# A macaron transformer block on one core: loads by first use, the first weight split on VectorE, the inverse deviation spread by transposing a broadcast column, and stores zeroed in a norm block

## The chip, the cores and the metric

The kernel runs on one core of a Trainium2 chip. The metric is the device time of one execution in microseconds (us). Each execution is one launch; the input tensors lie in device memory at its start and the output is there at its end.

## What is computed

The input x is 4 x 512 x 128 in float32 (four batches of 512 tokens). The reference, cut to what matters:

```python
def ffn_stack(x):                        # twice, with the same weights
    for i in range(6):
        # local attention, 16 heads of 64, window 32 (looks one window back)
        qkv = shift(x) @ Wqkv[i]         # 128 -> 3 x 1024
        q = rotary(l2norm(q) * q_scale[i]); k = rotary(l2norm(k) * k_scale[i])
        x = softmax(8 * q k^T, masked) v @ Wo[i] + x
        # gated feed-forward, 128 -> 2 x 341 -> 128
        xs = shift(x)
        xn = (xs - mean) / sqrt(var + 1e-5) * g[i] + b[i]
        a, gate = split(xn @ W1[i] + b1[i])
        x = (a * gelu(gate)) @ W2[i] + b2[i] + x
    return x

x = x + 0.5 * ffn_stack(layernorm(x))
x = x + sigmoid_attention(layernorm(x))  # 16 heads of 8 over all 512 tokens
x = x + 0.5 * ffn_stack(layernorm(x))
```

## The kernel before

All engines run programs written out by hand; every dependence is a semaphore wait, and nothing is reordered by a scheduler. The program is a row of blocks. At the end of a block all five engines meet, so the slowest of them ends it:

1. a first block (L327): loads, constants, 20 TensorE transposes that bring the tokens and the four 128 x 128 weights of the sigmoid attention into the layout feature x token;
2. `norm_block(False, True, ...)` (L391): the first layer norm, with `first_high` (ScalarE) and `first_low` (GpSimd) hung behind the norm's own work;
3. `stack(0)`: six layers of local attention and feed-forward over four batches; a layer's batch is four tiles of 128 tokens. Work is pipelined: while tile T is projected, T-1 is scored and T-2 is multiplied with the values; the feed-forward of a batch follows up to two batches behind. The order on each queue is that of the function `step`;
4. `norm_block(True, True)`, `global_attention()`, `norm_block(False, True)`, `stack(1)`, `norm_block(True, False)` and a last block that turns the result and stores it.

In a **norm block** TensorE multiplies with a matrix of 1/128 (means, L452), VectorE subtracts (L413), ScalarE squares (L435), TensorE sums the squares into one column of 128 values per tile (L457), and GpSimd raises the 128 x 16 variances to the power -0.5 (L442, tile `rall`). This is one value per token, standing in partitions; the multiply needs it along the free dimension and the same in all partitions. Before the change VectorE multiplies the unit matrix `ident` with each column (L419, four operations of 128 x 512 into `sq`), and TensorE multiplies a matrix of ones with that (L462), which leaves the row in all partitions of PSUM. VectorE then multiplies (L426).

The feed-forward in a stack does the same per batch: `f_rstd` (power, L1208) and `f_diag` (L1213, tile `diag`) on GpSimd in the step s == 3, and `f_rep` (L728, PSUM tile `fa`) on TensorE in the step s == 0 of the next batch, between the values' matmuls of one tile and its scores. VectorE's `f_scale` (L1087) reads it.

**Weights.** Wqkv is multiplied by 64 and split into two float16 parts, high and low. For layer 0 that is done in the first norm block: ScalarE scales `w_stage` in place (L304, four pieces), casts it to `w_hi` (L316, six pieces), and GpSimd subtracts (L322, six pieces into `w_lo`). GpSimd also multiplies the rotary tables with the layer's scales (L309). Later layers are split inside the stack (L910, L1197) and kept in device memory.

**Loads.** SP issues all of them. In the first block it first increments 62 semaphores by their credits (values that stand for work before the first tile), then issues 31 DMAs. TensorE and VectorE wait until ten of them have landed (`loaded` at 160).

**Stores.** The sigmoid attention wants three buffers zeroed (`zero_stores`, L477 to L481), two of them in `arena` and `w_stage`, which the stack uses too. GpSimd does that at the end of its program in `stack(0)`.

## Time and profile before

| | |
|---|---|
| median of 3 runs | 3652.7 us (3648.79 to 3658.39) |
| the profiled execution | 3656.53 us |
| its span, first to last instruction | 3654.8 us |
| mean granted clock of TensorE | 0.961 of 2.4 GHz |
| instructions | 147212 |
| two stacks | about 51 to 1706 us and 1970 to 3644 us |
| sigmoid attention | about 1727 to 1951 us |

The profile is of one execution, recorded by the hardware. A row names a line of the kernel, an engine, an operation, what it writes and reads, and how often. PE is TensorE's matmul and PEld its weight load, DVE is VectorE, ACT ScalarE, POOL GpSimd, SP the engine that issues DMAs. A float32 matmul that is no transpose shows as two records (two passes) with a weight load each; a transpose shows as one. The last bracket of a timeline row tells how long the engine had been idle and what released it; "issue" is time in which it waited for nothing that the profile shows.

### The profile page before, as it was taken

What the parts mean: (1) busy time and instruction counts of PE and PEld (TensorE: products, weight loads), DVE (VectorE), ACT (ScalarE), POOL (GpSimd) and SP (SyncE); (2) the same over time, 40 slices, a digit from 0 to 9 for tenths busy, and PEclk for the clock granted to TensorE, in tenths of its full rate; (3) what the DMA queues carried; (4) which work ended last, traced back from release to release, by engine and by line L of the source; (5) the groups of instructions that cost most, each with busy time, mean ns of one, the idle gap of its engine ahead of it and who ended that gap; (6) DMA issues with size and microseconds to landing.
All of it is one profiled execution on the core that took longest, in us unless ns stands there. A gap on an engine that the chain in (4) does not pass through costs nothing. (4 is left out here: it accounts for less than half of the span.)

```text
span 3654.8 us, 147212 instructions
## 1 busy us (share of the span) xinstructions
PE 3287.4 (90%) x61692; PEld 2149.2 (59%) x61692; DVE 2817.2 (77%) x4178; ACT 2230.3 (61%) x3970; POOL 2340.6 (64%) x2167
## 2 busy tenths in 40 slices
PE   5899999999999999996897899989999999999996
PEld 2566666666666666663223566666666666666664
DVE  4788888887887888882344788877877788888883
ACT  3566676765665666662774566665666566666663
POOL 4677787776776777772003677666666667777761
PEclk8999999999999999997998899999999999999997
DMA  3234334334334333320001233323323333333321
GB/s 118 74 92 112 87 92 117 86 85 115 80 87 112 82 91 97 84 72 18 21 1 31 69 77 93 81 72 92 79 74 92 76 77 94 86 78 96 82 73 32
DMA packets 216859, 289.96 MB, mean 79 GB/s; under 512 B 61068, under 2 KB 105864, under 8 KB 215304
## 3 DMA queue, kind: packets, MB, share of 16 engines
q1 hardware_dynamic: 216200, 280.54, 29.8%
q8 instruction: 491, 8.04, 0.9%
q14 instruction: 168, 1.38, 0.1%
HBM read 43.43 MB, written 10.49 MB: 15 GB/s over the span
## 5 line engine op out<-in xcount | busy, mean ns | idle before, releaser
L1166 POOL TENSOR_TENSOR rot<-t 128x512 f32<-128x512 f32 x768 | 975.1, 1273 | 309.4 <-DVE t L1025 289.7
L1172 POOL TENSOR_TENSOR qkn<-rot,rn 128x512 f32<-128x512 f32 x768 | 793.1, 1043 | 174.7 <-DVE rn L1048 174.7
L1024 DVE TENSOR_TENSOR t<-duo,table 128x512 f32<-128x512 f32 x768 | 526.5, 686 | 156.0 <-ACT sq L854 144.4
L1178 POOL TENSOR_TENSOR prob<-prob,rsum 128x512 f32<-128x512 f32 x192 | 297.0, 1547 | 417.7 <-DVE rsum L1067 417.0
L1025 DVE TENSOR_TENSOR t<-duo,table 128x512 f32<-128x512 f32 x768 | 522.4, 680 | 0.0
L693 PE MATMUL sv_all<-pT,arena 64*64 64x32 f32 x24576 | 419.7, 221 | 82.8 <-issue 82.7
L625 PE MATMUL duo<-w_pair,in_hi 128*128 128x512 f16 x1152 | 452.1, 392 | 34.6 <-POOL in_lo L1193 15.7
L860 ACT ACTIVATE arena<-duo 128x512 f32<-128x512 f32 x384 | 226.8, 591 | 403.5 <-PE duo L627 400.5
L854 ACT ACTIVATE sq<-duo 128x512 f32<-128x512 f32 x768 | 443.7, 600 | 39.9 <-PE duo L627 38.5
L649 PE MATMUL duo<-ident,qkn 128*128 128x128 f32 x3072 | 456.6, 280 | 9.0 <-issue 6.9
L1031 DVE TENSOR_REDUCE n<-sq 128x16 f32<-128x1024 f32 x384 | 464.3, 1209 | 0.0
L693 PEld LDWEIGHTS sv_all<-pT,arena 64*64 64x64 f32 x24576 | 392.0, 136 | 120.9 <-issue 120.6
L626 PE MATMUL duo<-w_pair,in_hi 128*128 128x512 f16 x1152 | 449.8, 390 | 5.1 <-issue 5.1
L627 PE MATMUL duo<-w_pair,in_lo 128*128 128x512 f16 x1152 | 449.3, 390 | 4.9 <-issue 4.9
L649 PEld LDWEIGHTS duo<-ident,qkn 128*128 128x128 f32 x3072 | 370.3, 143 | 125.5 <-issue 41.2
L887 ACT ACTIVATE oT<-sv_all 128x512 f32<-128x512 f32 x384 | 208.4, 594 | 280.7 <-PE sv_all L693 280.7
L666 PE MATMUL sv_all<-kT,qT 64*32 64x64 f32 x24576 | 305.3, 228 | 78.4 <-issue 78.2
L707 PE MATMUL ps<-oT,wo_sb 128*128 128x256 f32 x1536 | 364.8, 380 | 0.8 <-issue 0.8
L666 PEld LDWEIGHTS sv_all<-kT,qT 64*32 64x32 f32 x24576 | 263.0, 106 | 173.6 <-issue 173.3
L880 ACT ACTIVATE pT<-duo 128x512 f32<-128x512 f32 x384 | 212.9, 597 | 228.2 <-PE duo L679 227.5
L1055 DVE TENSOR_REDUCE smax<-sv_all 128x16 f32<-128x1024 f32 x192 | 234.2, 1220 | 134.7 <-PE sv_all L666 134.2
L707 PEld LDWEIGHTS ps<-oT,wo_sb 128*128 128x128 f32 x1536 | 286.0, 191 | 48.1 <-issue 4.8
(125 smaller groups left out, 5002.8 us busy)
## 6 DMA issues: line engine op xcount, KB each, us to landing
arena<-arena SPq DMA_DIRECT2D x1152, 128.0 KB, 2.4
arena<-arena SPq DMA_DIRECT2D x768, 64.0 KB, 2.0
w_pair<-w_split SPq DMA_DIRECT2D x44, 256.0 KB, 4.2
w_stage<-in_L_ffn_Wqkv SPq DMA_DIRECT2D x6, 1536.0 KB, 8.6
w_split<-split SPq DMA_DIRECT2D x30, 256.0 KB, 2.6
wo_sb<-in_L_ffn_Wo SPq DMA_DIRECT2D x12, 512.0 KB, 4.2
xsh<-xs SPq DMA_DIRECT2D x48, 128.0 KB, 2.5
f_in<-xs SPq DMA_DIRECT2D x48, 128.0 KB, 2.2
```

Of the source, the lines that this page charges most:

```text
L625: pe.matmul(dst, in_hi[:, q, cols], wcols(w_hi), start=True, stop=False)
L626: pe.matmul(dst, in_hi[:, q, cols], wcols(w_lo), start=False, stop=False)
L627: return pe.matmul(dst, in_lo[:, q, cols], wcols(w_hi), start=False, stop=True)
L649: last = pe.transpose(tr[c % 2][:, i * P:(i + 1) * P], qkn[:, 0, c, i * P:(i + 1) * P], ident[:, :])
L666: last = pe.matmul(sv[par][w * WIN:(w + 1) * WIN, pair * KEYS:(pair + 1) * KEYS], qT[r, p, pair, w * WIN:(w + 1) * WIN], kT[r, p, pair, w ...
L693: last = pe.matmul(sv[half_of][par * DH:(par + 1) * DH, j * P + w * WIN:j * P + (w + 1) * WIN], vw[r, v, w, j * P + par * DH:j * P + (par ...
L707: last = pe.matmul(fa[:, 0:2 * P], wo_sb[:, c, :], oT[:, c, cols], start=c == 0, stop=c == PAIRS - 1)
L1024: dve.tensor_tensor(t1[:, b, :].rearrange("p (h d) -> p h d", d=DH), src, cos, ALU.mult)
L1025: dve.tensor_tensor(t2[:, b, :].rearrange("p (h k d) -> p h k d", k=2, d=hd), halves, sin, ALU.mult).then_inc(dve_rot, 1)
L1031: dve.tensor_reduce(n2[:, 2 * h:2 * h + 2, :], sq[:, 2 * h:2 * h + 2, :].rearrange("p c (h d) -> p (c h) d", d=DH), axis=AX.X, op=ALU.add) ...
L1166: pool.tensor_tensor(rot[:, c, :], t1[:, c % 2, :], t2[:, c % 2, :], ALU.add).then_inc(pool_add, 1)
L1172: pool.tensor_tensor(qkn[:, 0, c, :].rearrange("p (h d) -> p h d", d=DH), rot[:, c, :].rearrange("p (h d) -> p h d", d=DH), rn[:, c, :].un ...
```

## The change

- The 62 credit increments move from SP to GpSimd, behind its memsets. The first block's SP part keeps seven DMAs: `ident`, the tokens, four attention weights, and Wqkv of layer 0. The other 24 (mask, rotary tables, scales, `slot`, `sel`, output and feed-forward weights) are issued by SP in the first norm block. TensorE and VectorE wait for the first two only; TensorE waits for the four weights ahead of turning them; `sel` and `slot` are waited for in the sigmoid attention.
- The first split: ScalarE casts with the factor 64 directly, without the scaling pass; VectorE computes 64 w - high (one operation of two inputs, six pieces) in the norm block, between its variance and its multiplies, and casts the mask there. GpSimd keeps the four tables.
- The inverse deviation: TensorE transposes a column of `rall` (or `rstd`) that is broadcast to 128 x 128, one transpose per tile, straight into PSUM. The operations L419, L462, L1213 and L728 are gone, and the tile `diag`.
- `zero_stores` runs at the start of GpSimd's part of the second norm block.

The core of the diff:

```diff
-        diag = sb("diag", [P, TILES, P])
...
         def first_high(act):
-            for i in range(4):
-                scale_w(act, 0, i)
+            act.wait_ge(w_loaded, (0 + 2) * 16)
             for c in range(6):
-                act.wait_ge(act_wst, layer_done(0, 3, 4))
-                act.activation(w_hi[:, c * CH:(c + 1) * CH], w_stage[:, c * CH:(c + 1) * CH], ACT.Copy).then_inc(act_whi, 1)
-
-        def first_low(pool):
-            scale_table(pool, 0, 0)
+                act.activation(w_hi[:, c * CH:(c + 1) * CH], w_stage[:, c * CH:(c + 1) * CH], ACT.Copy,
+                               scale=W_SCALE).then_inc(act_whi, 1)
+
+        def first_low(dve):
             for c in range(6):
-                pool.wait_ge(act_whi, layer_done(0, c, 6))
-                pool.tensor_tensor(w_lo[:, c * CH:(c + 1) * CH], w_stage[:, c * CH:(c + 1) * CH],
-                                   w_hi[:, c * CH:(c + 1) * CH], ALU.subtract).then_inc(pool_wlo, 1)
-            for s in range(1, TILES):
+                dve.wait_ge(act_whi, layer_done(0, c, 6))
+                dve.scalar_tensor_tensor(w_lo[:, c * CH:(c + 1) * CH], w_stage[:, c * CH:(c + 1) * CH], W_SCALE,
+                                         w_hi[:, c * CH:(c + 1) * CH], ALU.mult, ALU.subtract).then_inc(w_low, 1)
+            dve.wait_ge(loaded, 32)
+            dve.tensor_copy(maskb[:, :, :], maskf[:, :, :]).then_inc(const_ready, 1)
+
+        def first_tables(pool):
+            pool.wait_ge(loaded, 32)
+            for s in range(TILES):
                 scale_table(pool, 0, s)
+
+        def first_loads(sp):
+            sp.dma_start(maskf[:, :, :], mask_in).then_inc(loaded, 16)
+            sp.dma_start(rope[:, :, :, :], rope_in.rearrange("(t p) k d -> p t k d", p=P)).then_inc(loaded, 16)
+            load_scales(sp, 0)
+            sp.dma_start(slot[:, :], slot_in).then_inc(g_loaded, 16)
+            sp.dma_start(sel[:, :, :, :], sel_in).then_inc(g_loaded, 16)
+            load_out_weights(sp, 0)
+            load_ffn_weights(sp, 0)
...
             def _(sp):
-                for s, credit in credits.values():
-                    if credit:
-                        sp.sem_inc(s, credit)
...
                 pool.memset(f_in[:, 0:1], 0.0).then_inc(const_ready, 1)
+                for s, credit in credits.values():
+                    if credit:
+                        pool.sem_inc(s, credit)
...
             def _(pe):
-                pe.wait_ge(loaded, 160)
+                pe.wait_ge(x_loaded, 32)
...
                 pe.wait_ge(init_act, 3)
+                pe.wait_ge(gw_loaded, 64)
...
-                    dve.wait_ge(ln_pool, k_norm + 1)
-                    for b in range(BATCHES):
-                        dve.tensor_tensor(sq[:, b, :].rearrange("p (t c) -> p t c", t=TILES),
-                                          ident[:, :].unsqueeze(1).broadcast_to([P, TILES, P]),
-                                          rall[:, b, :].unsqueeze(2).broadcast_to([P, TILES, P]),
-                                          ALU.mult).then_inc(ln_dve, 1)
+                    if then_dve is not None:
+                        then_dve(dve)
...
+                    if first_pool is not None:
+                        first_pool(pool)
                     pool.wait_ge(ln_dve, dve_n * k_norm + BATCHES + 1)
...
+                    pe.wait_ge(ln_pool, k_norm + 1)
                     for b in range(BATCHES):
-                        pe.wait_ge(ln_dve, dve_n * k_norm + BATCHES + 2 + b)
-                        pe.matmul(ps[b][:, :], ones_w[:, :], sq[:, b, :], start=True, stop=True).then_inc(ln_pe, 1)
+                        for i in range(TILES):
+                            last = pe.transpose(ps[b][:, i * P:(i + 1) * P], rall[:, b, i:i + 1].broadcast_to([P, P]), ident[:, :])
+                        last.then_inc(ln_pe, 1)
...
-                    pe.wait_ge(pool_diag, batch_done(B))
-                    pe.matmul(fa[:, :], ones_w[:, :], diag[:, :, :].rearrange("p t c -> p (t c)"),
-                              start=True, stop=True).then_inc(pe_rep, 1)
+                    pe.wait_ge(pool_rstd, batch_done(B))
+                    for i in range(TILES):
+                        last = pe.transpose(fa[:, i * P:(i + 1) * P], rstd[:, i:i + 1].broadcast_to([P, P]), ident[:, :])
+                    last.then_inc(pe_rep, 1)
...
-                    if s == 3 and f1:
-                        f_diag(B - 1)
...
-                if half == 0:
-                    pool.wait_ge(pe_pv, tile_done(B_LAST * TILES + TILES - 1))
-                    zero_stores(pool)
...
-        norm_block(False, True, first_high, first_low)
+        norm_block(False, True, loads=first_loads, then_act=first_high, then_dve=first_low, then_pool=first_tables)
         stack(0)
-        norm_block(True, True)
+        norm_block(True, True, first_pool=zero_stores)
```

The order in which SP issues, before, from its first instruction to the end of the first norm block (names are destination<-source, sizes are partitions x elements; L327 and L1277 are the ends of blocks):

```order
L333 DMA ident<-const_ident 128x128
L334 DMA arena<-in_L_attn_x 128x16x128
...
L336 DMA hid<-in_L_attn_Wo 128x128
L337 DMA maskf<-const_mask 128x128
L338 DMA rope<-const_rope 128x4x256
L339 DMA slot<-const_slot 128x2
L340 DMA sel<-const_sel 128x1024
L273 DMA w_stage<-in_L_ffn_Wqkv 128x3072
L279 DMA qks<-in_L_ffn_q_scale 128x64
...
L294 DMA vec<-in_L_ffn_b 128x1
L327 UNCONDITIONAL_BRANCH
L1277 UNCONDITIONAL_BRANCH
```

and in the change (L338 ends the first block, L403 the norm block):

```order
L341 DMA ident<-const_ident 128x128
L342 DMA arena<-in_L_attn_x 128x16x128
...
L344 DMA hid<-in_L_attn_Wo 128x128
L272 DMA w_stage<-in_L_ffn_Wqkv 128x3072
L338 UNCONDITIONAL_BRANCH
L432 UNCONDITIONAL_BRANCH
L330 DMA maskf<-const_mask 128x128
L331 DMA rope<-const_rope 128x4x256
L278 DMA qks<-in_L_ffn_q_scale 128x64
...
L293 DMA vec<-in_L_ffn_b 128x1
L403 UNCONDITIONAL_BRANCH
```

The mask, the tables and all that followed now stand behind the first block's end. What VectorE does in the first norm block from its subtractions on, before:

```order
L413 TENSOR_TENSOR xs<-resid,duo 128x512 x4
L415 TENSOR_SCALAR vall<-sv_all 128x16
L419 TENSOR_TENSOR sq<-ident,rall 128x512 x4
L426 TENSOR_TENSOR xs<-xs,duo 128x512 x4
L399 UNCONDITIONAL_BRANCH
```

GpSimd in the same block, before (L399 ends it):

```order
L442 TENSOR_TENSOR rall<-vall,half_neg 128x16
L309 TENSOR_TENSOR table<-rope,qks 128x256
L322 TENSOR_TENSOR w_pair<-w_stage,w_pair 128x512 x6
L309 TENSOR_TENSOR table<-rope,qks 128x256 x3
L399 UNCONDITIONAL_BRANCH
```

VectorE there in the change (L403 ends the block):

```order
L419 TENSOR_SCALAR vall<-sv_all 128x16
L319 SCALAR_TENSOR_TENSOR w_pair<-w_stage,w_pair 128x512 x6
L322 CAST maskb<-maskf 128x128
L426 TENSOR_TENSOR xs<-xs,duo 128x512 x4
L403 UNCONDITIONAL_BRANCH
```

and GpSimd:

```order
L447 TENSOR_TENSOR rall<-vall,half_neg 128x16
L308 TENSOR_TENSOR table<-rope,qks 128x256 x4
L403 UNCONDITIONAL_BRANCH
```

The six operations on `w_pair` left GpSimd and stand on VectorE ahead of its last multiplies. TensorE in the step s == 0 of a batch in a stack, around `f_rep`, before:

```order
L649 MATMUL duo<-ident,qkn 128x128 x4
L693 MATMUL sv_all<-pT,arena 64x32 x64
L649 MATMUL duo<-ident,qkn 128x128 x4
L728 MATMUL ps<-diag,ones_w 128x512
L625 MATMUL duo<-w_pair,in_hi 128x512
L626 MATMUL duo<-w_pair,in_hi 128x512
L627 MATMUL duo<-w_pair,in_lo 128x512
L659 MATMUL sv_all<-maskb,identb 128x512 x2
L666 MATMUL sv_all<-kT,qT 32x64 x64
```

and in the change:

```order
L656 MATMUL duo<-ident,qkn 128x128 x4
L700 MATMUL sv_all<-pT,arena 64x32 x64
L656 MATMUL duo<-ident,qkn 128x128 x4
L736 MATMUL ps<-ident,rstd 128x128 x4
L632 MATMUL duo<-w_pair,in_hi 128x512
L633 MATMUL duo<-w_pair,in_hi 128x512
L634 MATMUL duo<-w_pair,in_lo 128x512
L666 MATMUL sv_all<-maskb,identb 128x512 x2
L673 MATMUL sv_all<-kT,qT 32x64 x64
```

One matmul of 512 columns (two records in the trace) became four transposes of 128; its place in the queue is the same.

## Rows read from the trace of the kernel before

**Rows 1.** Stretches of one layer each: us, busy per engine, PEclk, DMA share, GB/s
```profile
1244.66:1503.85 259.19, 243.66 (x5049) 167.96 (x5048) 227.10 (x337) 171.31 (x314) 196.15 (x184) 1.00 0.36 92
...
2640.91:2917.96 277.05, 254.36 (x5050) 172.89 (x5049) 220.50 (x337) 168.18 (x308) 189.50 (x177) 0.96 0.32 81
...
sum 2664.47, PE 2482.10 PEld 1703.36 DVE 2246.10 ACT 1708.87 POOL 1930.20; mean PE 248.21 PEld 170.34 DVE 224.61 ACT 170.89 POOL 193.02
```

**Rows 2.** The page, part 1: busy us, share of the span, instructions
```profile
PE 3287.4 (90%) x61692; PEld 2149.2 (59%) x61692; DVE 2817.2 (77%) x4178; ACT 2230.3 (61%) x3970; POOL 2340.6 (64%) x2167
```

**Rows 3.** Timeline 0 to 30 us: start us, us, engine, line, operation, idle before
```profile
4.38 0.41 SPq L333 DMA_DIRECT2D ident<-const_ident  x1
...
5.00 0.88 SPq L334 DMA_DIRECT2D arena<-in_L_attn_x  x1
...
15.42 3.77 PE L368 MATMUL duo<-ident,arena 128*128 128x128 f32 x16 [15.42 <-DMA sel<-const_sel]
...
20.67 0.20 ACT L382 ACTIVATE veps<-ident 128x1 f32<-128x1 f32 x1
...
25.20 0.43 SPq L294 DMA_DIRECT2D vec<-in_L_ffn_b  x1
...
26.07 6.18 PE L452 MATMUL duo<-resid,mean_w 128*128 128x512 f32 x8 [5.93 <-PEq L327]
```

**Rows 4.** DMA issues of 0 to 40 us: KB each, us to landing
```profile
arena<-in_L_attn_x SPq DMA_DIRECT2D x1, 0.5 KB, 6.3
```

**Rows 5.** Timeline 30 to 56 us, the first norm block and the next start
```profile
36.60 3.22 ACT L316 ACTIVATE w_pair<-w_stage 128x512 f16<-128x512 f32 x6
...
39.90 5.88 DVE L419 TENSOR_TENSOR sq<-ident,rall 128x512 f32<-128x512 f32 x4 [3.02 <-POOL rall L442]
...
40.51 8.52 POOL L322 TENSOR_TENSOR w_pair<-w_stage,w_pair 128x512 f16<-128x512 f32 x6
...
45.70 2.47 DVE L426 TENSOR_TENSOR xs<-xs,duo 128x512 f32<-128x512 f32 x4
...
51.38 0.95 POOL L1263 MEMSET arena<- 32x1024 f32 x1 [0.31 <-POOLq L399]
```

**Rows 6.** Timeline around a power operation on GpSimd in a stack
```profile
2502.13 1.02 POOL L1208 TENSOR_TENSOR rstd<-veps,half_neg 128x4 f32<-128x4 f32 x1
...
2502.19 0.19 DVE L1037 SCALAR_TENSOR_TENSOR n2f<-n 128x32 f32<-128x32 f32 x1 [0.30 <-issue]
```

**Rows 7.** Timeline of TensorE, steady part of the first stack
```profile
820.79 1.04 PE L649 MATMUL duo<-ident,qkn 128*128 128x128 f32 x8
...
821.66 2.74 PE L747 MATMUL ps<-hid,w_sb 128*128 128x512 f32 x6
...
849.94 1.02 PE L728 MATMUL ps<-diag,ones_w 128*128 128x512 f32 x2
...
850.80 0.38 PE L625 MATMUL duo<-w_pair,in_hi 128*128 128x512 f16 x1
```

**Rows 8.** The page, part 3: packets, MB, share of 16 engines
```profile
q8 instruction: 491, 8.04, 0.9%
```

**Rows 9.** Timeline of the last batch of the first stack
```profile
1686.32 1.02 POOL L1208 TENSOR_TENSOR rstd<-veps,half_neg 128x4 f32<-128x4 f32 x1 [27.72 <-DVE veps L1082]
...
1688.64 2.08 PE L728 MATMUL ps<-diag,ones_w 128*128 128x512 f32 x2 [2.72 <-POOL diag L1213]
```

**Rows 10.** Timeline: stores zeroed, and the second norm block
```profile
1688.53 1.80 POOL L477 MEMSET w_stage<- 128x2048 f32 x1
...
1699.08 0.24 POOL L481 MEMSET arena<- 128x64 f32 x1
...
1707.00 2.50 DVE L404 SCALAR_TENSOR_TENSOR resid<-xs,resid 128x512 f32<-128x512 f32 x4 [0.33 <-PEq L1276]
...
1716.01 2.90 POOL L442 TENSOR_TENSOR rall<-vall,half_neg 128x16 f32<-128x16 f32 x1 [16.69 <-DVE vall L415]
...
1725.62 0.69 DVE L426 TENSOR_TENSOR xs<-xs,duo 128x512 f32<-128x512 f32 x1 [0.17 <-PE duo L462]
```

49 lines of the change are left out of this document (20 added, 29 removed).

## The prediction, made before the changed kernel was run

> **What bounds the kernel now.** I read three things in this order: layer-long stretches for the bound, the timelines of the serial places (start, first norm, end of a stack, second norm), and single operations for prices. In the ten layer stretches TensorE is busy 2482.1 of 2664.5 us, 93%; VectorE follows with 84% [rows 1]. Inside a stack TensorE sets the pace, so work taken from its queue there counts nearly in full, and what leaves GpSimd (64% busy [rows 2]) counts for nothing. Between the stacks the kernel is a chain of single operations, and each stretch is read by what ends its block. The first block ends with SP, not with arithmetic: SP's first DMA starts at 4.38 us, behind its 62 credit increments; TensorE's first transposes wait until 15.42 for the tenth transfer; ScalarE ends at 20.87; but SP is issuing until 25.63, and TensorE starts the norm at 26.07 [rows 3].
>
> **1. Loads by first use.** The credits move to GpSimd, which has nothing else to do there. The other engines begin at about 0.75 us, so I set SP's first DMA there, 3.6 us earlier. The tokens, issued at 5.00, need 6.3 us to land, at 11.3 [rows 3, 4]; now they land at 7.7 and TensorE starts there instead of at 15.42. From the start of the transposes to ScalarE's end are 20.87 - 15.42 = 5.45 us [rows 3], which gives 13.2. SP has only seven DMAs and ends earlier. With the 0.44 us between SP's end (25.63) and TensorE's start (26.07) the norm begins at 13.7: **-12.4 us**. The 24 deferred DMAs are issued in the norm block: they took from 9.37 to 25.63 less one, some 15.8 us at most, and that block will last about 19. If SP ran late it would be the next bound. The mask and rope loads come first, so the new wait on VectorE ahead of the mask cast finds them landed.
>
> **2. First norm block.** It starts at 26.07 and the stack's first GpSimd instruction at 51.38, 25.3 us [rows 3, 5]. GpSimd ended it: its split took 8.52 from 40.51, then three tables. Count from the block's start: the power operation ends at 39.87, so at +13.8. TensorE now waits for that alone and turns 16 columns; 16 transposes with their evictions between took 3.77 at the start [rows 3]. So the last group is ready at +17.7, the last multiply (2.47 for four [rows 5]) ends at +18.5, and the next block starts at about +19. VectorE is to do six splits before those multiplies. ScalarE's six casts (3.22 [rows 5]) now stand 3.0 us earlier, since the scaling pass is gone, so they end as the variance is ready, at +10.8. The split's price is not in the trace. The nearest rows are four two-input VectorE operations of the same size: 5.88 together beside GpSimd's split, 1.47 each [rows 5], and 2.50, 0.62 each, with GpSimd not reading [rows 10]. At 0.62 the splits and the mask cast end at +14.7, hidden; at 1.47 they end at +19.8, and the four multiplies push the next start to +22.7. Saved: 6.3 or 2.6. I take **-5.5**, near the first, since only the last splits meet the tables.
>
> During a power operation a two-input VectorE operation took its usual 0.19 us [rows 6]. The Trainium skill ("SBUF — State Buffer", section SBUF: two separate sides) says against this change that a VectorE operation with two SBUF inputs and a GpSimd operation that reads SBUF exclude each other for the whole instruction. The one overlap in these rows does not agree for the power operation, while the 1.47 beside the split does agree; what the rule would make of the time is the third case below.
>
> **3. Stacks.** Per batch one matmul of 512 columns in two passes (849.94 to the next start at 850.80, 0.86 us) becomes four transposes (eight run from 820.79 to 821.66, so 0.435) [rows 7]: 0.42 us less in TensorE's queue, in 46 steady batches 19.3. A fifth I leave to places where TensorE then only waits longer, because it is idle in 7% of these stretches: **-15.5**. GpSimd loses 48 expansions of 1.04 us, hidden. Below, nothing (if another chain sets the pace); above, 19.3.
>
> A broadcast column as the loaded operand isn't in the trace; I price it as the transposes there, between 0 more and, at worst, the whole saving of 0.42.
>
> **4. Instruction fetch.** Layers of equal work last from 259.19 to 277.05 us [rows 1]. The queue that brings instructions made 491 transfers of 8.04 MB [rows 8], 16.4 KB each; TensorE's stream is 2 x 61692 records [rows 2] and some 2,300 waits, so 64 bytes each and 256 to a piece. TensorE's idle time ended by "issue" sits inside the runs of 128 small matmuls at places that wander from layer to layer, as the piece borders do. Counted in the program, a batch takes ten pieces and 7 instructions, so the borders walk 161 places in a stack's 23 steady batches, and the walks lie more over the dear places than the cheap. Now a batch has 4 more: 11 x 23 = 253, one whole turn in each stack. Dear and cheap places then weigh alike, whatever the starting place. Taking the times of all two-tile steps of both stacks, sorted by the place of the border, and weighing all places alike gives 8 to 13 us less; I take **-9**, low in that span, with 0 as the other bound.
>
> **5. End of each stack.** There the chain is bare: power from 1686.32 to 1687.34, expansion, matmul from 1688.64 to 1690.72 [rows 9]. Now four transposes at the low clock (3.77 / 4 = 0.94) follow the power directly: until 1688.5. Saved 2.15, twice: **-4.3**.
>
> **6. Second and third norm.** The zeroing took from 1688.53 to 1699.32, 10.8 us, beside TensorE's tail. In the norm it starts at about 1706.95 and ends at 1717.75, while the power operation could start at 1716.01 [rows 10]: it waits 1.7 us. After it, from 1718.91 the old way took until 1726.31; transposes and the last multiply need 3.77 + 1.0. Saved 2.6, less 1.7: **-0.9**. The third norm repeats the rows without the wait: **-2.6**.
>
> **Sum:** 12.4 + 5.5 + 15.5 + 9 + 4.3 + 0.9 + 2.6 = 50.2 us. The profiled execution took 3656.5 (span 3654.8) and would take 3606.3; it stands 3.8 above the median of the three runs, 3652.7, which gives **3602.5, say 3603**.
>
> **The rivals.** *TensorE does not set the pace:* VectorE at 84% and its round trips do, and 3 and 4 give nothing. For it: 84% busy in order. Against: TensorE's idle time is almost all its own issue. Then 3652.7 - 25.7 = 3627.
>
> *The power operation holds VectorE's second port:* one split runs, then VectorE waits out the 2.90 us [rows 10] and the other five alternate with four tables, so the block ends at about +24, and term 2 is 1.3: 3607. For it: the 5.88 us [rows 5]. Against: [rows 6]. That block's timeline decides.
>
> *The piece borders come to rest on the dear places:* slower. If my count of instructions is off and the wander stops where a layer costs 277.05 against the mean of 266.4 [rows 1], twelve layers cost 127 more, against the 41.2 of the other terms: 3652.7 + 86 = 3739. It decides from 3.4 us more per layer on. Against: it needs a standstill, and the change adds a movement.
>
> *The early start is not there:* SP begins at 4.38 for a reason other than the credits. Term 1 is then 8.8, and the time 3606.
>
> **How the numbers follow.** Forecast 0.68, no pace 0.17, port 0.10, late start 0.03, borders 0.02. A measurement of this kernel tells about 0.3%, 11 us, from no change: only the last case is slower, and I give 0.03 to a mixture that ends inside 11 us; faster keeps 0.95. The range: all bounds at their best (term 2 at 6.3, 3 at 19.3, 4 at 13) give 58.8, or 3594, less 5 for the scatter of the runs (3648.8 to 3658.4) 3589; I write 3588. Upward it must hold the pace case, 3627, with a little scatter: 3630.
>
> **What would show it.** Right: ident's DMA at about 0.8, the norm's first matmul near 13.7, the stack's first memset near 33; the four transposes at 0.44 per batch; layers between 259 and 277 with the order of cheap and dear changed, averaging near 264; the second power operation 1.7 us behind its input. Wrong: a norm block that SP or the splits end; transposes of the broadcast column over 0.15 us each; layers shorter by nothing although TensorE's busy time fell; all layers near 277.

## The result, and the profile after

| | before | after |
|---|---|---|
| median, us | 3652.7 (five runs, 3648.79 to 3660.18) | 3637.5 (five runs, 3629.93 to 3641.03) |
| ratio of the runs, after to before | | 0.9952, 95% interval 0.9933 to 0.9970 |
| profiled execution / its span, us | 3656.5 / 3654.8 | 3641.03 / 3639.3 |

The change is faster by 0.48%, some 17 us of the 50 forecast, and the time lies above the range (3588 to 3630). The forecast of 3603 was wrong, and the rival "TensorE does not set the pace" (3627) came nearest of those that forecast a gain.

The page after, part 1, and part 3 for the instruction queue; they answer to [rows 2] and [rows 8]:

```profile
PE 3267.8 (90%) x61812; PEld 2154.0 (59%) x61812; DVE 2807.7 (77%) x4172; ACT 2225.6 (61%) x3966; POOL 2286.0 (63%) x2113
...
q8 instruction: 492, 8.06, 0.9%
```

TensorE's busy time fell by 19.6 us, from 3287.4 to 3267.8, but the span by 15.5 only: work went and waits came.

Timeline after, the start and the first norm, against [rows 3, 5]:

```profile
0.74 0.40 SPq L341 DMA_DIRECT2D ident<-const_ident  x1
...
7.83 3.77 PE L371 MATMUL duo<-ident,arena 128*128 128x128 f32 x16 [7.83 <-DMA arena<-in_L_attn_x]
...
13.48 3.67 PE L457 MATMUL duo<-resid,mean_w 128*128 128x512 f32 x8 [1.03 <-PEq L338]
...
20.75 3.71 DVE L319 SCALAR_TENSOR_TENSOR w_pair<-w_stage,w_pair 128x512 f16<-128x512 f32 x6
20.91 3.28 POOL L447 TENSOR_TENSOR rall<-vall,half_neg 128x16 f32<-128x16 f32 x1 [19.72 <-DVE vall L419]
...
24.25 3.67 PE L468 MATMUL duo<-ident,rall 128*128 128x128 f32 x16 [3.63 <-POOL rall L447]
...
27.07 0.43 SPq L293 DMA_DIRECT2D vec<-in_L_ffn_b  x1
...
27.96 0.69 DVE L426 TENSOR_TENSOR xs<-xs,duo 128x512 f32<-128x512 f32 x1 [0.17 <-PE duo L468]
...
29.16 0.95 POOL L1263 MEMSET arena<- 32x1024 f32 x1 [1.85 <-POOLq L403]
```

The norm's first matmul stands at 13.48 (26.07 before, forecast 13.7) and the stack's first instruction at 29.16 (51.38 before, forecast 33). So the start gave 22.2 us where 17.9 were forecast. The rest is lost later. A burst is the row of 128 small matmuls with which TensorE makes the `outputs` (or the `scores`) of one tile of 128 tokens. Cut at the first matmul of the first and the last burst of `outputs` in each stack, the profiled executions divide so. The second pair of columns is a second profile of each kernel, both taken later on another chip:

| stretch, us | before | after | before, again | after, again |
|---|---|---|---|---|
| to the first burst | 88.9 | 66.8 | 90.4 | 67.2 |
| stack 0, 95 tiles | 1573.2 | 1602.0 | 1585.2 | 1596.4 |
| between the stacks | 345.1 | 336.8 | 343.9 | 336.3 |
| stack 1, 95 tiles | 1590.7 | 1582.8 | 1596.6 | 1585.9 |
| after the last burst | 57.0 | 50.8 | 51.1 | 54.1 |

Outside the stacks 36.6 us went in one pair and 27.8 in the other, where 25.7 were forecast, although the last stretch of the second pair is 3 longer. In the two stacks together, where 24.5 us were to go, 20.9 came on top in one pair and 0.5 in the other. So single executions of one kernel differ by up to 18 us in their stacks, and the size of the loss is read from the ratios of many runs.

The waits of TensorE, in us, times and the longest (first the kernel before, then after); this view was not shown ahead of the prediction, and two of its lines would have changed it:

```profile
PE sv_all L693 <- issue: 82.7, 62, 3.4
PE sv_all L666 <- issue: 78.2, 60, 3.1
PE ps L734 <- ACT gel L932: 27.3, 45, 3.8
```

```profile
PE sv_all L700 <- issue: 93.8, 64, 4.0
PE sv_all L673 <- issue: 85.5, 61, 4.9
PE ps L742 <- ACT gel L940: 27.4, 46, 3.7
```

L693, now L700, is the burst of `outputs` and L666, now L673, that of `scores`: 128 pairs of load and matmul each, 256 instructions, in every tile. Their stalls on "issue" grew by 18.4 us. And TensorE waits for a gelu 45 times, in 43 of the 48 batches, for 0.44 us as the median (46 times and 0.42 after). The longest of these waits are those of the bare ends of the stacks.

A long one of the stalls, of after: timeline of TensorE, and the windows around it (the fields are the window, its length, busy time and count of PE, PEld, DVE, ACT and POOL, the granted clock, the DMA share and GB/s):

```profile
1140.38 1.35 PE L673 MATMUL sv_all<-kT,qT 64*32 64x64 f32 x113
1146.65 0.47 PE L673 MATMUL sv_all<-kT,qT 64*32 64x64 f32 x15 [4.92 <-issue]
...
1147.45 0.63 PE L633 MATMUL duo<-w_pair,in_hi 128*128 128x512 f16 x1
```

```profile
1140.00:1144.00 4.00, 1.73 (x116) 1.19 (x113) 1.25 (x4) 0.63 (x2) 3.29 (x5) 1.00 1.11 426
1144.00:1148.00 4.00, 1.35 (x18) 0.63 (x19) 0.79 (x1) 0.00 (x0) 0.31 (x1) 0.68 0.33 89
1148.00:1152.00 4.00, 4.00 (x9) 1.46 (x8) 2.95 (x4) 1.66 (x3) 0.00 (x0) 0.50 0.15 35
```

The burst stops after 113 of its 128 pairs for 4.92 us. Around its start, from 1140 to 1144, the DMA engines are full at 426 GB/s: this is the 1.5 MB load of the next layer's weights, issued at 1138.20. The trace has one transfer of instructions in this time. It is of 16384 bytes and begins at 1144.06, when the load has slackened, and TensorE goes on 2.6 us behind its start.

Then the granted clock is 0.50 (1.2 GHz), and a matmul of 512 fp16 columns takes 0.63 instead of 0.38 us. It stays so until about 1152.3, 5.6 us at half speed. As an estimate, half of these 5.6 us are lost, so the stop has cost some 7.7 us where the row shows five.

The trace also settles where such stops stand. If TensorE's stream is counted through its records (matmuls, weight loads, waits and increments), 121 of the 125 stalls on "issue" in these bursts end at the position 193 or 194 modulo 256, and so do 118 of 122 in the kernel before. As the median they end 2.4 us after a transfer of 16384 bytes of instructions began. So the piece borders make the stalls. Each burst has 256 instructions and meets a border once, but only a third of the borders cost something.

### The profile page after: what moved, and what is told of

Same layout as the page of the kernel before. It is cut to its first block and busy times, and to the rows that moved or that the text cites. A ratio compares the mean times of both kernels' runs of the same rounds, so it can differ in the third digit from the quotient of the medians.

```text
span 3639.3 us, 147341 instructions
## 1 busy us (share of the span) xinstructions
PE 3267.8 (90%) x61812; PEld 2154.0 (59%) x61812; DVE 2807.7 (77%) x4172; ACT 2225.6 (61%) x3966; POOL 2286.0 (63%) x2113
## 5 line engine op out<-in xcount | busy, mean ns | idle before, releaser
L700 PE MATMUL sv_all<-pT,arena 64*64 64x32 f32 x24576 | 417.2, 221 | 93.9 <-issue 93.8
L700 PEld LDWEIGHTS sv_all<-pT,arena 64*64 64x64 f32 x24576 | 389.6, 136 | 130.8 <-issue 130.8
L673 PE MATMUL sv_all<-kT,qT 64*32 64x64 f32 x24576 | 308.4, 230 | 85.8 <-issue 85.5
L673 PEld LDWEIGHTS sv_all<-kT,qT 64*32 64x32 f32 x24576 | 265.5, 107 | 185.7 <-issue 185.3
```

Of the source, the lines that this page charges most:

```text
L673: last = pe.matmul(sv[par][w * WIN:(w + 1) * WIN, pair * KEYS:(pair + 1) * KEYS], qT[r, p, pair, w * WIN:(w + 1) * WIN], kT[r, p, pair, w ...
L700: last = pe.matmul(sv[half_of][par * DH:(par + 1) * DH, j * P + w * WIN:j * P + (w + 1) * WIN], vw[r, v, w, j * P + par * DH:j * P + (par ...
```

## The experiments

The times of whole executions in this section are ratios to the kernel before on the same chip, since its median was 3668, 3666, 3660 and 3648 in the four sessions. A time given against the changed kernel is a difference of two such ratios (its own is 0.9952, and 0.9953 in c1 below), with an interval of some 10 us to either side. The bands in the expectations stand in the microseconds of the first chip, so a ratio is laid on them by way of 3652.7. One per cent is 36.5 us. "Place" is the position, 0 to 255, that the first instruction of a batch's third burst of `outputs` has in its piece of 256 instructions; it is counted in the program. Batch times are differences between the starts of such bursts, four tiles apart.

### The two parts of the loss, taken apart

Two theories: the places of the piece borders ate the gain (term 4 of the prediction has the wrong sign), or TensorE's queue does not set the pace (term 3 is nothing), or both. Four kernels ran on one chip, beside the kernel before; the changed kernel itself did not run there.

**e1**: the changed kernel, with the old way inside the stacks (GpSimd expands to `diag` again, TensorE does the one matmul), at the places of the changed kernel. TensorE's side of the edit:

```diff
 def f_rep(B, wo_between):
...
-    pe.wait_ge(pool_rstd, batch_done(B))
-    for i in range(TILES):
-        last = pe.transpose(fa[:, i * P:(i + 1) * P], rstd[:, i:i + 1].broadcast_to([P, P]), ident[:, :])
-    last.then_inc(pe_rep, 1)
+    for _ in range(5):
+        pe.sem_inc(pad, 1)
+    pe.wait_ge(pool_diag, batch_done(B))
+    pe.matmul(fa[:, :], ones_w[:, :], diag[:, :, :].rearrange("p t c -> p (t c)"),
+              start=True, stop=True).then_inc(pe_rep, 1)
```

> The changed kernel, but inside the stacks GpSimd expands the inverse deviation to diagonals again and TensorE spreads it with the one fp32 matmul. Five empty semaphore increments a batch in TensorE's stream keep every instruction at the same place of its 256-instruction piece as in the changed kernel (within one), so that only the queue work differs. If TensorE sets the pace in the stacks, 0.42 us a batch comes back, and up to 5 x 0.06 us of increments with it, in 48 batches, and 2.1 us at each end of a stack: 3637.5 + 24 to 38, that is 3662 to 3675. If another chain sets the pace (the rival 'TensorE does not set the pace'), the time is 3637.5 + 4 to 10, 3641 to 3648.

Measured: 0.9964 (0.9945 to 0.9984), against 0.9952 and, below, 0.9953 of the changed kernel: 4 us more, at the lower edge of the rival's 4 to 10 and far from the other band. These 4 us hold the two stack ends too, worth 4.4 by the rows of term 5. So in the batches between, the transposes are worth nothing that this comparison can tell.

**e2**: the kernel before, put at the new places by increments alone.

> The kernel before, with empty semaphore increments in TensorE's stream (17 ahead of its first wait, 32 in the second norm, 5 a batch) that put every batch of both stacks at the place of its 256-instruction piece that it has in the changed kernel. The work is that of the kernel before. If the places ate the gain: stack 0 takes some 20 us or more longer than in the kernel before, stack 1 about as long, and with the increments' own 5 x 0.06 us x 48 the time is 3675 to 3695. If the places count for nothing, only the increments show: 3653 to 3667, both stacks alike.

Measured: 1.0032 (1.0012 to 1.0053), 12 us more. Laid on 3652.7 this is 3664, inside the band in which the places count for nothing (3653 to 3667), and below the other. But that band allowed the increments up to 14 us, and they cost little here. The spreading matmul starts 0.11 us behind the start of the last transpose before it, as the median of 46 batches, with the five increments between them as without; the mean is 0.13 longer, 6 us in all, at a spot where little of it counts (y below). So most of the 12 us, with their interval of 4 to 19, are the places'.

The profile's sums alone leave the size open: stack 0 takes 1595.5 us (1585.2 and 1573.2 in the two profiles at its own places, 1596.4 and 1602.0 in those of the changed kernel), stack 1 1591.6 (1596.6 and 1590.7). Batch by batch it is plain. Over the 46 batches of both stacks the times of e2 correlate by 0.90 with those of the changed kernel, which has its places and other work, and by 0.16 with those of the kernel before, which has its work and other places. The four profiles with the same places have nearly the same times, although e2 and e1 do the old work. Nine of the 46 batches follow, in us; an asterisk marks a batch in which the layer changes:

| stack, place | after | after, again | e1 | e2 |
|---|---|---|---|---|
| 0, 45 | 66.6 | 66.8 | 67.1 | 66.9 |
| 0, 107* | 72.5 | 71.4 | 72.4 | 73.1 |
| 0, 119 | 65.0 | 64.5 | 66.1 | 65.5 |
| 0, 189 | 65.6 | 65.0 | 65.6 | 65.6 |
| 0, 203* | 74.9 | 74.5 | 74.3 | 74.6 |
| 0, 226 | 69.5 | 69.3 | 68.7 | 68.7 |
| 1, 160 | 62.8 | 62.8 | 62.8 | 64.4 |
| 1, 171 | 62.9 | 63.2 | 63.1 | 63.6 |
| 1, 219 | 68.0 | 69.0 | 68.3 | 68.8 |

Between the changed kernel and e2 the mean difference of a batch is 0.9 us, between the kernel before and e2 2.7. So the place sets most of what differs between batches, whichever of the two ways spreads the deviation.

The dear part is the layer change. In the ten batches in which the layer changes, e2 takes 24 us more than the kernel before in its first profile and 13 more than in its second; in the 36 ordinary ones it takes 1 and 7 less.

**e3**: the changed kernel shifted by half a piece (112 increments at TensorE's start, 16 in the first norm).

> The changed kernel with 128 empty semaphore increments in TensorE's stream ahead of stack 0, 112 of them while it waits for the first tokens: all piece borders of both stacks shift by half a piece, the work is the same. If places count: the batches in which a layer changes (68.5, 72.5, 70.2, 74.9 and 70.4 us in stack 0 now) take other times, their sum in both stacks falls by 5 to 20 us, and the time is 3618 to 3633. If places count for nothing: 3634 to 3641 and the same long batches at the same layers.

Measured: 0.9993 (0.9970 to 1.0015), 15 us more than the changed kernel, which neither theory expected. Its first transposes start at 17.89 us instead of 7.83: the increments were not hidden, and the stack's first instruction comes 9.7 us later. That leaves some 5 us, within the scatter. The long batches did move (74.9 us is gone; the longest is 73.5 at place 235), and the ten layer changes fell by 16 us in sum (11 against c1), as expected if places count. But the ordinary batches rose by more, so the two stacks took 10 to 12 us longer (3194.6 against 3184.9 and 3182.3), and the time did not fall. With 11 instructions of drift a batch each stack walks over all places once, and a shift only changes which layer change meets which place. The gain in time that I expected had no ground.

**e4**: the changed kernel, the staging of the next layer's weights cut in quarters.

```diff
-                        stage_weights(sp, l)
+                        stage_quarter(sp, l, 0)
...
+                            for i in range(1, 4):
+                                after[(1 + i) // 4].append(((1 + i) % 4, lambda i=i: stage_quarter(sp, l + 1, i)))
```

> The changed kernel, but in stack 0 the 1.5 MB load of the next layer's weights is issued as four quarters, one a tile, where it was one DMA. If the long stalls (4.9 us at 1146.65, then the low clock) are instruction pieces that wait behind that load, the five layer-change batches of stack 0 fall from 71.3 us to about 68.6 on average and the time by 8 to 15 us, to 3622 to 3630. If the stalls have another cause, the time stays within 3634 to 3641.

Measured: 0.9915 (0.9883 to 0.9948), 14 us less than the changed kernel, as expected, though the two intervals overlap. The layer changes of stack 0 take 68.4 us on average (70.3 in the changed kernel's second profile, 71.3 in its first). The same burst of the same tile now stalls so:

```profile
1137.58 0.34 PE L681 MATMUL sv_all<-kT,qT 64*32 64x64 f32 x15 [1.86 <-issue]
```

1.86 us instead of 4.92, at the same pair. The trace has the cause: the transfer of the piece begins 0.4 us after the burst does (1134.80 after 1134.38), where it began 3.7 after it in the changed kernel (1144.06 after 1140.38), and in both TensorE goes on 2.6 to 2.8 us behind the transfer's start. The piece had waited for the 1.5 MB.

### The place, held still

The stream of a batch has 2571 instructions, ten pieces and 11. Here four increments that `wait_apart` adds to `outputs` are left out, and seven waits that stood as instructions of their own ride on matmuls close by, such as:

```diff
-def three_pass(dst, q, cols, wcols):
+def three_pass(dst, q, cols, wcols, waits):
     pe.matmul(dst, in_hi[:, q, cols], wcols(w_hi), start=True, stop=False)
+    early(waits)
     pe.matmul(dst, in_hi[:, q, cols], wcols(w_lo), start=False, stop=False)
+    early(waits)
...
-    wait_apart(pe, v_loaded[s], windows_done(B))
+    pe.wait_ge(v_loaded[s], windows_done(B))
```

A batch is then ten pieces exactly. Increments ahead of a stack choose the place at which it stays.

**l1, held at cheap places:**

> The changed kernel with the same work, but 11 instructions a batch fewer in TensorE's stream: 4 empty increments are gone and 7 waits ride on neighbouring matmuls, so that a batch is 10 pieces of 256 instructions exactly (3 more where a layer changes). Increments while TensorE waits anyway (22 ahead of its first transposes, 60 and 20 in the second and third norm) set the place: 40 to 60 all through stack 0, 157 to 177 through stack 1, where batches took 62.8 to 65 us. If places decide: the ordinary batches take 62.8 to 65.5 us instead of 66.3 on average, and the time is 3637 less 80 to 150, 3490 to 3560. If places don't matter, 3630 to 3640.

**l2, held at dear ones:**

> The same stream as the run held at the cheap places, with other increments ahead of stack 0 (112, 28 and 60): places 217 to 237 through stack 0 and 254 to 18 through stack 1, where batches took 67.5 to 70 us. If places decide: the ordinary batches take 67.5 to 70 us, layer changes up to 74, and the time is 3637 plus 60 to 120, 3700 to 3760. If places don't matter, the same time as that run within 6 us.

**c1, b1**, the changed kernel and the one before, once more beside them:

> The changed kernel once more, as it is, as the yardstick for the runs beside it on this chip: 0.993 to 0.997 of the kernel before. If the batch times are set by where the 256-instruction pieces of TensorE's stream begin, the profile repeats them batch by batch within about 1 us outside the layer changes (60.2, 64.2, 66.6 for the first three of stack 0, 62.8 and 62.9 for the two cheapest of stack 1). If they are chance, they come in another order.

> The kernel before once more, for its profile on this chip beside the others. If places decide, its batch times repeat in order within about 1 us outside the layer changes, and from the first batch's power operation to the last stack 0 takes some 20 us less than in the changed kernel on the same chip. If that difference was chance, the stacks are within 10 us.

Measured: l1 0.9598 (0.9568 to 0.9628), l2 0.9953 (0.9934 to 0.9972), c1 0.9953 (0.9935 to 0.9970). Windows of the same 1400 us of c1, l1 and l2:

```profile
100.00:1500.00 1400.00, 1283.54 (x26209) 884.89 (x26208) 1164.76 (x1742) 895.86 (x1644) 995.84 (x921) 0.98 0.35 92
```

```profile
100.00:1500.00 1400.00, 1328.71 (x27782) 922.83 (x27780) 1240.43 (x1843) 946.53 (x1737) 1051.51 (x972) 1.00 0.37 97
```

```profile
100.00:1500.00 1400.00, 1306.35 (x26487) 902.03 (x26488) 1152.65 (x1751) 899.40 (x1653) 1003.97 (x930) 0.96 0.35 93
```

In these rows stand the length, the busy time and count of PE, PEld, DVE, ACT and POOL, the granted clock, the DMA share and GB/s. At the cheap place TensorE does 27782 records where it did 26209, its clock stays at 1.00, and ordinary batches take 63.5 and 63.9 us in the two stacks (66.7 and 66.2 in c1). l1 and l2 have the same stream and work inside the stacks; these take 3048.1 and 3177.7 us, so 130 us hang on the place alone. The stalls on "issue" in the bursts are 81 us in l1 and 173 in l2, and part of the rest goes with the clock. l1 is in its band (130 us less, of 80 to 150). l2 missed its own: it was expected 60 to 120 us slower than the changed kernel and has its time. Its ordinary batches took 66.4 us, not 67.5 to 70, and 17 us of l2's time lie ahead of the stacks (first burst at 85.9 us instead of 68.8), since the increments kept TensorE from its transposes until 17.90. So a leaner stream is worth something of its own. c1 repeated its first profile's batch times: those named in the expectation are within 0.6 us, 27 of the 36 ordinary batches within 1, and the largest differences are 2.8 (at the places 93 and 112). Of b1, a single execution, one half of the expectation held: the order is much the same (the correlation with its first profile is 0.88, and the dearest batch of stack 0 is again that at place 130, 72.1 after 70.8), but stack 0 took only 11 us less than c1's, not 20, and both stacks together the same.

**l5**: what of l1 is place, what is the leaner stream?

```diff
 def f_rep(B, wo_between, waited):
+    for _ in range(11):
+        pe.sem_inc(pad, 1)
```

> The stream of the held kernels (4 increments a batch gone, 7 waits on neighbouring matmuls), with 11 empty increments a batch ahead of the spreading, so that the places wander again through the very places of the changed kernel (stack 0 the same, stack 1 within 4), and 16 ahead of the first transposes. If holding the place made the held kernel fast (3512.7 against 3642.9), its gain is gone: ratio to the kernel before 0.992 to 0.997, the two stacks 3170 to 3190 us between their first and last outputs burst as in the changed kernel (3182). If it was the leaner stream, the ratio stays at 0.96 to 0.97 and the stacks near 3050 to 3080.

Measured: 0.9829 (0.9802 to 0.9856), between the two answers, and so are the stacks with 3128.2 us. From the changed kernel to l5 there are 1.24% or 45 us, which are the leaner stream's; from l5 to l1 there are 2.31% or 84 us. These are not the held place's alone. Eleven increments are not hidden as five were: they put 0.93 us between the transpose and the spreading, as the median. By y below, 0.86 us of extra work at that spot costs 15 to 25 us, so the leaner stream may be worth that much more and the held place that much less. The waits of TensorE show where the first part came from (l5):

```profile
PE sv_all L717 <- issue: 95.2, 68, 4.0
PE ps L757 <- issue: 35.8, 45, 2.3
...
PE sv_all L690 <- issue: 16.0, 18, 3.3
```

The stalls in the second burst, 85.5 us in the changed kernel, are 16.0; the row of 35.8 is the 11 increments ahead of the spreading.

**l3**: both stacks at 40 to 60.

> The kernel held at the cheap places (3512.7 us), with 139 more empty increments between the stacks, most of them where TensorE waits, so that stack 1 too stands at places 40 to 60 as stack 0 does. There stack 0's layer changes took 64.3 us on average, while stack 1 at 157 to 177 took 69.7, 69.3, 66.2 in three of them. If the place decides this too, stack 1 takes 8 to 14 us less, the stretch between the stacks up to 5 more, and the time is 3500 to 3509. If stack 1's layer changes are dear for another reason: 3512 to 3518.

Measured: 0.9587 (0.9563 to 0.9611), the fastest kernel of the study, though not by more than its scatter from l1. Stack 1 took 1507.7 us instead of 1531.5, 24 less, more than expected. Half of that can be scatter: stack 1 of l4, at l1's places, took 1519.8, and stack 0 of l3, where nothing was changed, took 11 us more than l1's. The increments between the stacks gave back 11.4 (352.7 against 341.3), where I had allowed 5. That stack 1 is cheaper at 40 to 60 is likely, then, and not shown by time.

### Why the transposes gave nothing

**l4**: l1, but expansion and matmul as before, at l1's places.

> The kernel held at the cheap places (3512.7 us), but GpSimd expands the deviation and TensorE spreads it with the fp32 matmul, and four empty increments a batch keep every place. Here few stalls for instructions are left to swallow a gain. If TensorE's queue sets the pace where the deviation is spread, 0.42 us and the increments' 0.24 come back in 46 batches and 2.1 at each end of a stack: 3512.7 + 23 to 35. If the row of VectorE and ScalarE does: only the stack ends, the VectorE-bound rest is unchanged, 3512.7 + 2 to 8.

Measured: 0.9607 (0.9584 to 0.9631), 3 us more than l1, in the band of the VectorE and ScalarE row (2 to 8) and far from 23. Both stacks take 3044.2 us, 3.9 less than l1's. Even where fewer stalls are left to swallow a gain, none appears. The timelines of an undisturbed batch of stack 1, one with no stall on "issue" between two bursts, show why, of the changed kernel and of e1 at the same place. The rows are the burst, the spreading, the mask matmul that opens `scores`, the second gate matmul, and the next burst:

```profile
2107.07 2.07 PE L700 MATMUL sv_all<-pT,arena 64*64 64x32 f32 x128
...
2109.56 0.60 PE L736 MATMUL ps<-ident,rstd 128*128 128x128 f32 x4
...
2110.94 0.59 PE L666 MATMUL sv_all<-maskb,identb 128*128 128x512 bf16 x2
...
2118.87 1.13 PE L742 MATMUL ps<-sqd,w_sb 128*128 128x512 f32 x2 [0.64 <-ACT gel L940]
...
2122.01 1.19 PE L700 MATMUL sv_all<-pT,arena 64*64 64x32 f32 x68
```

```profile
2105.72 2.07 PE L703 MATMUL sv_all<-pT,arena 64*64 64x32 f32 x128
...
2108.22 1.08 PE L740 MATMUL ps<-diag,ones_w 128*128 128x512 f32 x2
...
2109.78 0.59 PE L669 MATMUL sv_all<-maskb,identb 128*128 128x512 bf16 x2
...
2117.52 1.13 PE L746 MATMUL ps<-sqd,w_sb 128*128 128x512 f32 x2 [0.44 <-ACT gel L944]
...
2120.65 0.55 PE L703 MATMUL sv_all<-pT,arena 64*64 64x32 f32 x24
```

From burst to mask matmul are 3.87 us with the transposes and 4.06 with the matmul: of the 0.42 saved, 0.19 is left. The mask matmul now starts 0.51 us behind the start of the last projection instead of 0.22, since it waits for ScalarE: the copy of the outputs (2109.27 to 2110.36), then that of the keys, which ends at 2110.84, 0.1 before it. The other 0.19 goes at the gelu: 0.64 waited instead of 0.44. From burst to burst are 14.94 and 14.93 us, and the kernel before has 14.93 to 14.94 in eleven such batches. What ScalarE waits for ahead of its exp is VectorE's row (of the changed kernel; VectorE, then ScalarE):

```profile
2111.26 0.67 DVE L1095 TENSOR_TENSOR xc<-xc,ps 128x512 f32<-128x512 f32 x1
2111.86 1.01 DVE L1050 TENSOR_TENSOR ya<-y 128x32 f32<-128x32 f32 x1
...
2113.24 1.22 DVE L1063 TENSOR_REDUCE smax<-sv_all 128x16 f32<-128x1024 f32 x1
2114.50 1.22 DVE L1065 TENSOR_TENSOR prob<-sv_all,smax 128x1024 f32<-128x1024 f32 x1
```

```profile
2115.76 1.06 ACT L882 ACTIVATE prob<-prob 128x1024 f32<-128x1024 f32 x1 [0.78 <-DVE prob L1065]
2116.83 1.28 ACT L954 ACT_TABLE_LOAD   x1
2118.13 0.69 ACT L940 ACTIVATE gel<-ps,b_sb 128x512 f32<-128x512 f32 x1
```

The multiply that uses the spread deviation (L1095) starts at 2111.26 without a wait, 1.1 us after the four transposes are done: it was queued behind other work. VectorE runs on without a gap, then exp, table load and gelu follow, and TensorE waits at their end. In e1 the gelu starts as far behind the burst as here, 11.06 us. Neither 0.42 us on TensorE nor the expansion on GpSimd lies on this chain.

**x, y**: the test of it. The same extra matmul of 0.86 us, far from that chain and on its flank:

```diff
 def f_mean(B):                                  # x
+    pe.matmul(fa[:, :], centre_w[:, :], f_in[:, :], start=True, stop=True)
     pe.matmul(fa[:, :], centre_w[:, :], f_in[:, :], start=True, stop=True).then_inc(pe_mean, 1)
...
 def f_rep(B, wo_between):                       # y
     pe.wait_ge(pool_rstd, batch_done(B))
+    pe.matmul(fa[:, :], centre_w[:, :], xc[:, :], start=True, stop=True)
```

> The changed kernel with the fp32 matmul of the mean (512 columns, 0.86 us) issued twice in every batch, at the start of the fourth tile, far from where the deviation is spread. Its counterpart, run beside it, has the same extra work at the place of the four transposes; the two streams lie within 4 instructions of each other at every place. If TensorE's queue sets the pace everywhere, both cost 0.86 x 48 = 41 us over the changed kernel (with some +-10 for the other places). If the transposes stand in a stretch that VectorE and ScalarE bound (TensorE waits 0.64 us for the first gelu right after it), this one costs 30 to 45 us and its counterpart 20 to 40 us less than this one. If nothing on TensorE sets the pace, neither costs over 10.

> The changed kernel with a throwaway fp32 matmul of 512 columns (0.86 us) ahead of the four transposes that spread the deviation. If TensorE's queue sets the pace there: 41 us over the changed kernel, as its counterpart. If VectorE's row of operations and the exp, table load and gelu behind it set the pace of that stretch, the 0.86 us fill the waits of 0.29 and 0.64 us that TensorE has there now: 0 to 15 us over the changed kernel, and 20 to 40 under its counterpart; the next outputs burst then begins at most 0.3 us later behind the one before (14.94 us now in undisturbed batches).

Measured: x 1.0062 (1.0040 to 1.0083), y 1.0021 (1.0003 to 1.0038): 40 and 25 us over the changed kernel. x is in its band, so away from that chain TensorE's queue does set the pace, nearly in full (0.86 x 48 = 41); y is 10 us above its own band, and the difference of 15 is short of 20. In the profiled executions the stacks are nearer to what was expected, 38 and 15 us over c1's. In the undisturbed batches y does what was expected: in 12 of them the next burst begins 15.25 us after the one before, 0.32 later for 0.86 more work, and TensorE waits less for the gelu:

```profile
2929.89 1.13 PE L743 MATMUL ps<-sqd,w_sb 128*128 128x512 f32 x2 [0.38 <-ACT gel L941]
```

0.32 in 46 batches would be 15 us. y's other 10 are open, and within its interval: x and y drift by 15 instructions a batch, not 11, and no run has the changed kernel's work with that drift.

## Why the prediction was wrong

**Term 1 (loads by first use): right.** DMA at 0.74, transposes at 7.83, the norm at 13.48: 12.6 us for 12.4.

**Term 2 (first norm): the mechanism right, the size too low.** The block took 15.7 us (13.48 to 29.16) instead of 25.3: 9.6, not 5.5. I had put the variance 10.8 us behind the block's start, as before; it came after 7.2 (20.66), because TensorE ran the norm's first eight passes in 3.67 us, at the high clock and after 1.03 us of idle time, against 6.18 after 5.93 [rows 3]. That is not assured: c1 repeats it, but in l1, where the block starts at 13.66, the same passes took 5.53. The splits cost the 0.62 us that I took (3.71 for six). Nearly all of them ran inside the power operation, which took 3.28 us instead of 2.90 [rows 10]. That rules out the rival in which it holds VectorE's port, and here the trace does not agree with the exclusive lock that the Trainium skill states ("SBUF — State Buffer", section SBUF: two separate sides): neither side waited for the other's end. The block's end was VectorE's last multiply (28.65); SP (27.50) and GpSimd's tables (27.31) were done just before.

**Term 3 (stacks, 15.5 us): wrong, and the step is the first sentence of the prediction's reading, "Inside a stack TensorE sets the pace, so work taken from its queue there counts nearly in full".** A share of 93% over a whole layer says nothing of the place of one operation. f_rep stands where VectorE's row, the exp, the table load and the gelu are the chain. In its place the runs showed nothing saved: l4 and e1 differ from their partners by 3 and 4 us, which the stack ends of term 5 explain, and undisturbed batches take 14.93 to 14.94 us either way. Elsewhere the reading holds (x: 40 us for 0.86 a batch). Nor was the idle time "almost all its own issue": in the stacks of the kernel before, 194 of 244 us were, and 26 were waits for the gelu. The rival had the outcome (no pace: 3 gives nothing), with VectorE named but not the place. That it came nearest is in part luck, since it also put term 4 at nothing, and the start gave 4 us more than forecast while the places cost 12.

**Term 4 (instruction fetch, -9 us): the mechanism right, its sign wrong.** Pieces of 256 instructions, stalls where their borders meet the bursts, times that follow the place: all shown, more strongly than I had claimed (l1, l2). A burst uses a whole piece in 2.07 us (2107.07), where one lasts 6.3 us on average in a batch of 63. The Trainium skill gives the instruction cache 32 KB, and 128 KB on TensorE, in lines of 16 KB or 256 instructions, of which it says there are only two ("Advanced Engine Details and Errata", section ISA Cache). On the line the trace agrees (492 transfers of 16384 bytes, stalls at one position modulo 256); how many lines TensorE has, no run here shows. But the failed step is "dear and cheap places then weigh alike", with the gain of 8 to 13 that I drew from it. I averaged the two-tile steps as if their price depended on the place only. It depends on what else runs: at layer changes the same border meets the weight loads. Those five batches of stack 0 rose from 67.5 to 71.3 us on average (67.7 to 70.3 in the second pair), 19 or 13 us in all; the five of stack 1 went up by 5 in one pair and down by 4 in the other. The 36 ordinary batches did fall, by 10 and 14 us, near the 8 to 13 of the forecast (by 1 and 7 in e2, which has the places alone). e2 prices the new places at +12 us by time, within 4 to 19, where -9 stood in the sum.

**Terms 5 and 6 (stack ends and norms): right.** The last batches of stack 0 and the second norm, after, against [rows 9, 10]:

```profile
1688.46 1.02 POOL L1216 TENSOR_TENSOR rstd<-veps,half_neg 128x4 f32<-128x4 f32 x1 [22.71 <-DVE veps L1090]
...
1717.89 0.23 POOL L488 MEMSET arena<- 128x64 f32 x1
1718.00 2.90 POOL L447 TENSOR_TENSOR rall<-vall,half_neg 128x16 f32<-128x16 f32 x1
```

From the power operation to VectorE's multiply (1690.68) are 2.22 us instead of 4.43: 2.2 saved, 2.15 forecast. In the second norm the power operation waited for the zeroing, 0.8 us instead of 1.7, because the variance (1717.20) was itself late: the norm's first eight passes took 5.40 us there, against 3.70 before and in c1, where the power operation waited 2.5 us.

**The sum again,** with what was measured: start and first norm -22.2, stack ends -4.4, second and third norm some -3.7 (-1.3 and -2.4), places +12 (4 to 19), transposes between the stack ends 0. That is -18, against -17 (-11 to -24) by the ratio. I gave 0.95 to faster, which was so, but joined two estimates of the stacks that were both of the kind that a share or an average gives, and the range had no case in which the places cost instead of giving; only the rival at 3739, outside it, had one.

## What to carry to other kernels

Before costing an operation taken off the busiest engine, go to its place in the timeline and find the next wait of that engine: what it waits for there is what sets the end, and a wait that already stands behind it swallows the saving. In an unrolled kernel with bursts of small matmuls, count the instructions of one period: if it is not a whole number of pieces, the time wanders with the borders, and a comparison of two versions mixes their places in. Holding the period at ten pieces exactly pays only at a cheap place: here the cheap and the dear one are 130 us apart, and held at the dear one, even the leaner stream was no faster than the changed kernel. Held at the cheap place, with the leaner stream, the kernel gained 130 us over the changed one, more than seven times the change itself. Put large loads where no burst needs its next piece, or cut them up (e4, some 14 us here).

## What was not expected of the hardware

- The place of its instructions sets most of a batch's time, on different chips and with different work: 35 of 46 batches of e2 are within 1 us of the changed kernel's, and 9 within 1 us of those of the kernel before.
- Nearly all stalls in the bursts end at one position of 256 (121 of 125 in the changed kernel), 2.4 us as the median after a transfer of 16384 bytes of instructions began.
- A stall of 4.92 us was followed by 5.6 us at 1.2 GHz (the windows around 1146.65), which by the estimate above adds more than half to its price.
- An empty semaphore increment took 0.15 us on TensorE's idle queue (112 of them end at 17.89: 17.15 / 112), against 0.06 on SP (62 in 3.6 us [rows 3]). In the stacks, five of them behind queued matmuls were hidden as the median (e1, e2), and eleven took 0.93 us (l5).

```profile
17.89 3.70 PE L374 MATMUL duo<-ident,arena 128*128 128x128 f32 x16 [17.89 <-issue]
```

- Waits that ride on neighbouring matmuls, and four increments less, took 64 us of stalls out of the `scores` bursts (80.5 in c1, 16.0 in l5). Whether it was the waits just ahead of that burst or their number is open; no run moved them one at a time.
